# Graph attention on one core: the masks of the first four adjacency tiles written by GpSimd from plain loads instead of by adding DMAs

## The chip, the cores and the metric

The kernel runs on one core of one Trainium2 chip. The metric is the device time of one execution in microseconds (us).

## What is computed

Eight batches of 1,024 nodes with 128 features, and for each batch an int32 adjacency matrix of 1,024 x 1,024. The general function has four edge types, each with its own vector `a_k`; the data here hold only 0 (no edge) and 1 (edge), so `a_0` alone matters, and the kernel has a second, general path at its end that runs only where a check of the rows says that it must.

```python
e_k = einsum('bid,bjd->bij', h * a_k[:, 0], h)          # for k = 0..3
e_k = leaky_relu(e_k, 0.2)
scores = where(adj == 1, e_0, -9e15)                    # adj == 2, 3, 4 likewise with e_1, e_2, e_3
alpha = softmax(scores, axis=-1)
out = layernorm(x + einsum('bij,bjd->bid', alpha, h))   # h is x
```

## The kernel before

**Tiles and steps.** A tile is 128 rows of one batch's scores (128 x 1,024). There are 64 tiles, 8 in a batch, and all five engines run one hand-written list of steps s = 0, 1, 2, ...; no planner reorders it. In step s TensorE makes the scores of tile s (`scores`, L503 to L533: three products of split operands, L523, for the columns at and right of the diagonal; the columns left of it are transposes of tiles that are done, L531). ScalarE copies them (L722), VectorE applies the leaky slope (`leak`, L816), then the mask. TensorE transposes the probabilities two steps later (`turn`, L547), ScalarE copies the two halves out (L740), VectorE makes the low part of the second half (`split_low_probs`, L901), and the matmuls of `mix` follow in groups of four tiles from step 6 on, with GpSimd's `split_late` (L365, L367) and `split_x` (L381, L383) making their operands.

**Mask.** `edges` has 8 slots of one tile in bf16 (`RA = 8`): 0 where there is an edge and -1 where there is none. `mask_old` (L830) handles the columns left of the diagonal and `mask_new` (L842) the others; both read the tile's slot, scale it by a huge number and take the row's extreme along. L842 reads two tensors of SBUF (`leaky` and `edges`), L830 one (the scores come from PSUM). ScalarE's exponential (`exp`, L730) follows. VectorE's order in a step is `leak`, `mask_old`, `mask_new`, the low parts.

**How a slot is filled.** The slot is first set to -1 and then the adjacency's int32 rows are added to it by a DMA that converts and accumulates (`accum_op=ALU.add`), which GpSimd issues (`add_edges(q)`, L332 to L337, for the pair q of tiles 2q and 2q+1). The first eight slots are set by engines: slots 0 and 1 by VectorE (L905, L906), the others by GpSimd (L344). From pair 4 on the slot is cleared by a DMA out of `no_edges` (L278), issued by SyncE once the pair's masks have been read, and `add_edges` waits for that.

**The start.** SyncE issues the two halves of batch 0's x (L266), then batch 1's x (L268) and three small vectors (L270). GpSimd issues the adding DMAs of tiles 0 and 1 (L340, L342), sets the slots 2 to 7 and `no_edges`, and then issues pairs 1, 2 and 3 in a row (L346 to L349):

```python
for q in range(1, RA // 2):
    if q == 1:
        pool.wait_ge(x_loaded[1], 16)
    add_edges(q)
```

so that pair 1 is issued when batch 1's x has landed. The buffer `adj_sb` (int32, two tiles) is used by the general path alone.

Of the kernel before, what the change touches and what calls it, by code (L numbers as in the profile page):

```python
# [34 lines left out]
ALU = mybir.AluOpType  # L35
# [17 lines left out]
def gat_residual_norm(nc, x, adj, a_0, a_1, a_2, a_3, out):  # L53
# [16 lines left out]
    LATE = G // 2  # L70
    MIX_ORDER = (0, 1, 4, 5, 6, 7, 2, 3)
    OLD = TB - 1
    RA, AHEAD = 8, 4
    XS, X_AHEAD = 4, 13

    with ExitStack() as ctx:
        def sb(name, shape, dt=F32):
            return ctx.enter_context(nc.sbuf_tensor(name, shape, dt))
# [6 lines left out]

        edges = sb("edges", [P, RA, N], BF16)
        no_edges = sb("no_edges", [P, 2, N], BF16)
        adj_sb = sb("adj_sb", [P, 2, N], I32)
        leaky = sb("leaky", [P, P * TB * (TB + 1) // 2])
        masked = sb("masked", [P, 2, N])  # L90
        probs = sb("probs", [P, 2, N])
# [39 lines left out]
        aux = psum("aux", [P, HALF])  # L131

        adj_loaded = [sem(f"adj_loaded{i}") for i in range(RA // 2)]
        adj_first_loaded = sem("adj_first_loaded")
        a_loaded = sem("a_loaded")
        a_rest_loaded = sem("a_rest_loaded")
        x_first_loaded = [sem(f"x_first_loaded{i}") for i in range(2)]
# [2 lines left out]
        last_stored = sem("last_stored")  # L140
        consts_ready = sem("consts_ready")
        consts_step = sem("consts_step")
        first_cleared = sem("first_cleared")
        cleared = [sem(f"cleared{i}") for i in range(RA // 2)]
        no_edges_ready = sem("no_edges_ready")
        xT_ready = sem("xT_ready")
# [74 lines left out]
        def x_nth(n):  # L221

            return n // XS + (n % XS > 0)

        def x_turned_in(s):

            n, half = s // TB + 1, s % TB // G
            return [(n, half)] if s % G == 1 and n < B else []
# [32 lines left out]
        @block.sync  # L261
        def _(sp):
            for slot in range(2):
                sp.sem_inc(stored[slot], 16)
            for half in range(2):
                sp.dma_start(x_sb[:, 0, half * G:(half + 1) * G], x_b[0][:, half * G:(half + 1) * G]) \  # L266
                    .then_inc(x_first_loaded[half], 16)
            sp.dma_start(x_sb[:, 1], x_b[1]).then_inc(x_loaded[1], 16)  # L268
            for k, a in ((1, a_1), (2, a_2), (3, a_3)):
                sp.dma_start(a_sb[:, k:k + 1], a).then_inc(a_rest_loaded, 16)  # L270
            sp.wait_ge(no_edges_ready, 1)

            def step(s):
                if s % 2 == 0 and s + RA < T:

                    sp.wait_ge(masked_ready, s + 2)
                    slot = s // 2 % (RA // 2)
                    sp.dma_start(edges[:, 2 * slot:2 * slot + 2], no_edges[:]).then_inc(cleared[slot], 16)  # L278
                n, at = divmod(s + X_AHEAD, TB)
                if at == 0 and n < B:  # L280

                    if n >= XS:
                        sp.wait_ge(y_ready, TB * (n - XS + 1))
                    sp.dma_start(x_sb[:, n % XS], x_b[n]).then_inc(x_loaded[n % XS], 16)
                g, at = divmod(s - STORE, G)
                if at == 0 and 0 <= g < LAST_G - 1:

                    sp.wait_ge(normed_ready, g + 1)
                    sp.dma_start(out_g[g], normed[:, g % 2]).then_inc(stored[g % 2], 16)

            steps(step)
            sp.wait_ge(normed_ready, LAST_G)
            sp.dma_start(out_g[LAST_G - 1], normed[:, (LAST_G - 1) % 2]).then_inc(last_stored, 16)
            for pair in range(2):

                k = slice(2 * pair, 2 * pair + 2)
                sp.wait_ge(normed_ready, LAST_G + 1 + pair)
                sp.dma_start(out_g[LAST_G][:, k], normed[:, LAST_G % 2, k]).then_inc(last_stored, 16)
            for slot in range(2):
                sp.wait_ge(stored[slot], 16 * (LAST_G // 2) + 16)  # L300
            sp.wait_ge(last_stored, 16 * 3)

            def load_x(b):
                sp.wait_ge(g_done, b * TB + 1)
                sp.sem_inc(g_turn["sp"], 1)
                sp.dma_start(x_sb[:, 0], x_b[b]).then_inc(g_x_loaded, 16)

            def tile(n):
                sp.wait_ge(g_done, n + 1)
                sp.sem_inc(g_turn["sp"], 1)  # L310
                sp.dma_start(adj_sb[:, 0], adj_t[n]).then_inc(g_loaded, 16)
                sp.dma_start(g_rows, x_t[n]).then_inc(g_loaded, 16)
                sp.wait_ge(g_normed_ready, n + 1)
                sp.sem_inc(g_turn["sp"], 1)
                sp.dma_start(out_t[n], normed[:, 0, 0]).then_inc(g_stored, 16)
                sp.wait_ge(g_stored, n * 16 + 16)
                sp.sem_inc(g_done, 1)

            sp.sem_inc(g_done, 1)
            general(sp, load_x, tile)  # L320

        @block.gpsimd
        def _(pool):
# [5 lines left out]
            nc.gpsimd.affine_select(out=ident[:], in_=ident[:], compare_op=ALU.not_equal, fill=1.0, base=0,  # L329
                                    pattern=[[-1, P]], channel_multiplier=1).then_inc(consts_ready, 1)  # L330

            def add_edges(q):  # L332

                slot = q % (RA // 2)
                pool.wait_ge(cleared[slot], 16 * (q // (RA // 2) + 1))
                nc.gpsimd.dma_start(edges[:, 2 * slot:2 * slot + 2], adj_p[q], accum_op=ALU.add) \  # L336
                    .then_inc(adj_loaded[slot], 16)  # L337

            pool.wait_ge(first_cleared, 1)
            nc.gpsimd.dma_start(edges[:, 0], adj_p[0][:, 0], accum_op=ALU.add).then_inc(adj_first_loaded, 16)  # L340
            pool.wait_ge(cleared[0], 16)
            nc.gpsimd.dma_start(edges[:, 1], adj_p[0][:, 1], accum_op=ALU.add).then_inc(adj_loaded[0], 16)  # L342
            for q in range(1, RA // 2):
                nc.gpsimd.memset(edges[:, 2 * q:2 * q + 2].bitcast(F32), NO_EDGES).then_inc(cleared[q], 16)  # L344
            nc.gpsimd.memset(no_edges[:].bitcast(F32), NO_EDGES).then_inc(no_edges_ready, 1)
            for q in range(1, RA // 2):  # L346
                if q == 1:
                    pool.wait_ge(x_loaded[1], 16)
                add_edges(q)  # L349

            def split_low_u(n, half):

# [450 lines left out]
        def _(dve):  # L803
# [14 lines left out]

            def mask_old(t):
                J, slot = t % TB, t % 2  # L820
                if t == 0:
                    dve.wait_ge(adj_first_loaded, 16)
                else:
                    dve.wait_ge(adj_loaded[t // 2 % (RA // 2)], 16 * (t // RA + 1))
                if t >= 2:

                    dve.wait_ge(probs_ready, t - 1)
                if J:
                    old = slice(0, J * P)
                    nc.vector.tensor_tensor_reduce(masked[:, slot, old], S[:, slot, old], edges[:, t % RA, old],  # L830
                                                   -BIG, 3e38, ALU.add, ALU.min, oldmin[:, slot:slot + 1]) \
                        .then_inc(old_masked, 1)
# [69 lines left out]
                                        probsT_hi[:, g % 2, :, i].bitcast(F32), ALU.subtract) \  # L902
                    .then_inc(probsT_lo_ready, 1)

            nc.vector.memset(edges[:, 0].bitcast(F32), NO_EDGES).then_inc(first_cleared, 1)  # L905
            nc.vector.memset(edges[:, 1].bitcast(F32), NO_EDGES).then_inc(cleared[0], 16)  # L906
            dve.wait_ge(xT_ready, 2)
            nc.vector.tensor_copy(h_hi[:, 0, HALF:N], turned[:, 1]).then_inc(first_h_right_ready, 1)
            dve.wait_ge(a_loaded, 16)
# [128 lines left out]
```

## Time and profile before

| | us |
|---|---|
| median of 3 runs (270.93 to 271.57) | 271.45 |
| the profiled execution, its own time | 271.1 |
| its span in the trace | 269.2 |

| engine | busy us | share of the span |
|---|---|---|
| TensorE (PE) | 253.4 | 94% |
| VectorE (DVE) | 239.3 | 89% |
| GpSimd (POOL) | 216.8 | 81% |
| ScalarE (ACT) | 212.1 | 79% |

The mean granted clock of TensorE is 0.981 of full speed. The adding DMAs (the queue q0) take 56.6% of the 16 DMA engines' time over the span, all other DMAs (q1) 25.1%. In the rows, a time in brackets is how long the engine sat idle before the instruction, with what released it; `SPq` marks a DMA issued by SyncE.

### The profile page before, as it was taken

What the parts mean: (1) busy time and instruction counts of PE and PEld (TensorE: products, weight loads), DVE (VectorE), ACT (ScalarE), POOL (GpSimd) and SP (SyncE); (2) the same over time, 40 slices, a digit from 0 to 9 for tenths busy, and PEclk for the clock granted to TensorE, in tenths of its full rate; (3) what the DMA queues carried; (4) which work ended last, traced back from release to release, by engine and by line L of the source; (5) the groups of instructions that cost most, each with busy time, mean ns of one, the idle gap of its engine ahead of it and who ended that gap; (6) DMA issues with size and microseconds to landing.
All of it is one profiled execution on the core that took longest, in us unless ns stands there. A gap on an engine that the chain in (4) does not pass through costs nothing.

```text
span 269.2 us, 5013 instructions
## 1 busy us (share of the span) xinstructions
PE 253.4 (94%) x1557; PEld 210.4 (78%) x1557; DVE 239.3 (89%) x609; ACT 212.1 (79%) x385; POOL 216.8 (81%) x291
## 2 busy tenths in 40 slices
PE   7956999999999999999999999999999999999990
PEld 6745788788878788787878788787878788778770
DVE  2947979897889999899989999899999999999564
ACT  3584989888797979887898979987898979778610
POOL 8253586958979998999989998999989998967572
PEclk9995999999999999999999999999999999999997
DMA  5689999899689999899898999899898889920112
GB/s 138 96 92 184 192 220 182 142 150 221 125 143 181 166 168 176 154 216 183 170 156 174 164 165 183 155 222 175 174 157 167 122 139 195 100 60 4 39 41 78
DMA packets 30154, 40.17 MB, mean 149 GB/s; under 512 B 1968, under 2 KB 18352, under 8 KB 30128
## 3 DMA queue, kind: packets, MB, share of 16 engines
q0 software_dynamic: 8720, 16.78, 56.6%
q1 hardware_dynamic: 21264, 23.07, 25.1%
q8 instruction: 13, 0.21, 0.3%
q14 instruction: 13, 0.11, 0.1%
q10 hardware_dynamic: 144, 0.00, 0.0%
HBM read 37.75 MB, written 4.19 MB: 156 GB/s over the span
## 4 chain that ended last, share of the span: by engine, by line
PE 75%; DVE 10%; DMA 7%; issue 5%; ACT 1%; SPq 0%; DVEq 0%
PE turned L547 18%; PE S L523 16%; PE mix L574 9%; PE S L531 8%; PE mix L582 6%; PE mix L580 6%; PE mix L581 6%; DMA x_sb<-in_x_dram 4%; DMA edges<-in_adj_dram 3%; DVE probsT_lo L901 3%; DVE masked L842 2%; PE aux L613 2%; PE aux L484 2%; DVE masked L830 1%; PE S L574 1%
## 5 line engine op out<-in xcount | busy, mean ns | idle before, releaser
L547 PE MATMUL turned<-ident,probs 128*128 128x128 f32 x512 | 78.0, 276 | 6.2 <-DVE probsT_lo L901 4.3
L730 ACT ACTIVATE probs<-masked,negmax 128x1024 f32<-128x1024 f32 x64 | 73.2, 1144 | 11.2 <-DVE negmax L842 11.0
L547 PEld LDWEIGHTS turned<-ident,probs 128*128 128x128 f32 x512 | 62.1, 142 | 24.6 <-DVE probsT_lo L901 10.0
L842 DVE CUSTOM_DVE_ANT_0 masked<-leaky,edges,oldmin 128x896 f32<-128x896 f32 (+6 forms) x56 | 62.5, 1117 | 1.3
L722 ACT ACTIVATE leaky<-S 128x896 f32<-128x896 f32 (+7 forms) x63 | 40.8, 647 | 20.8 <-PE S L531 15.6
L901 DVE TENSOR_TENSOR probsT_lo<-turned,probsT_hi 128x512 fp32r<-128x512 f32 x64 | 43.8, 684 | 9.3 <-ACT probsT_hi L740 9.0
L816 DVE SCALAR_TENSOR_TENSOR leaky<-S,leaky 128x896 f32<-128x896 f32 (+7 forms) x63 | 45.7, 725 | 4.0 <-ACT leaky L722 4.0
L336 POOL DMA_DIRECT2D edges<-in_adj_dram x31 | 37.5, 1257 | 11.8 <-DMA edges<-no_edges 6.8
L740 ACT CAST probsT_hi<-turned 128x512 fp32r<-128x512 f32 x64 | 38.4, 600 | 5.6 <-PE turned L547 5.1
L367 POOL TENSOR_TENSOR late_lo<-probsT,late_hi 128x512 fp32r<-128x512 f32 x30 | 39.9, 1331 | 2.5
L830 DVE CUSTOM_DVE_ANT_0 masked<-S,edges 128x128 f32<-128x128 f32 (+6 forms) x56 | 38.1, 680 | 3.8 <-DMA edges<-in_adj_dram 3.8
L365 POOL TENSOR_SCALAR late_hi<-probsT 128x512 fp32r<-128x512 f32 x30 | 29.5, 983 | 13.4 <-ACT probsT L740 10.5
L740 ACT COPY probsT<-turned 128x512 f32<-128x512 f32 x64 | 37.0, 578 | 0.3 <-PE turned L547 0.3
L531 PE MATMUL S<-ident,leaky 128*128 128x128 f32 x224 | 34.4, 276 | 0.3 <-DVE leaky L816 0.3
L523 PE MATMUL S<-h_hi,u_hi 128*128 128x256 f32 (+3 forms) x94 | 32.4, 399 | 0.0
L531 PEld LDWEIGHTS S<-ident,leaky 128*128 128x128 f32 x224 | 27.1, 142 | 3.2 <-DVE leaky L816 0.5
L574 PE MATMUL mix<-probsT,x_sb 128*128 128x512 f32 x60 | 28.2, 593 | 0.0
L523 PE MATMUL S<-h_lo,u_hi 128*128 128x256 f32 (+3 forms) x94 | 27.6, 347 | 0.0
L523 PE MATMUL S<-h_hi,u_lo 128*128 128x256 f32 (+3 forms) x94 | 27.5, 346 | 0.0
L422 POOL TENSOR_SCALAR normed<-y,negmean,rstd 128x128 f32<-128x128 f32 x56 | 25.4, 464 | 1.5
L580 PE MATMUL mix<-probsT_hi,x_lo 128*128 128x512 f32 x60 | 26.1, 435 | 0.0
L355 POOL TENSOR_TENSOR u_lo<-u_sb,u_hi 128x512 fp32r<-128x512 f32 x14 | 20.6, 1472 | 4.8 <-ACT u_sb L711 4.8
(95 smaller groups left out, 482.2 us busy)
## 6 DMA issues: line engine op xcount, KB each, us to landing
edges<-in_adj_dram POOLq DMA_DIRECT2D x31, 512.0 KB, 8.4
edges<-no_edges SPq DMA_DIRECT2D x28, 512.0 KB, 4.1
out_dram<-normed SPq DMA_DIRECT2D x15, 256.0 KB, 3.7
x_sb<-in_x_dram SPq DMA_DIRECT2D x7, 512.0 KB, 6.7
x_sb<-in_x_dram SPq DMA_DIRECT2D x2, 256.0 KB, 3.4
edges<-in_adj_dram POOLq DMA_DIRECT2D x2, 256.0 KB, 8.6
out_dram<-normed SPq DMA_DIRECT2D x2, 128.0 KB, 2.2
a_sb<-in_L_gnn_a_dram SPq DMA_DIRECT2D x3, 0.5 KB, 8.5
```

The lines of the kernel that those rows point to most:

```text
L523: mm = nc.tensor.matmul(S[:, slot, c0:c1], u[:, b, rows], h[:, b, c0:c1], start=(n == 0), stop=(n == 2))
L531: mm = nc.tensor.transpose(S[:, slot, K * P:(K + 1) * P], leaky_cols(K, J * P, (J + 1) * P), ident[:])
L547: mm = nc.tensor.transpose(turned[:, half, k * P:(k + 1) * P], probs[:, t % 2, j * P:(j + 1) * P], ident[:])
L574: return nc.tensor.matmul(to, x_sb[:, g // 2 % XS, j], probsT[:, g % 2, j, rows], start=(j == 0), stop=False)
L580: nc.tensor.matmul(to, x_low, hi, start=False, stop=False)
L722: nc.scalar.mul(leaky_cols(J, J * P, N), S[:, t % 2, J * P:N], 1.0 / BIG).then_inc(copied, 1)
L730: nc.scalar.activation(probs[:, t % 2], masked[:, t % 2], ACT.Exp, bias=negmax[:, c:c + 1], scale=-1.0, accum_out=rowsum[:, c:c + 1]).then ...
L740: nc.scalar.copy(to[:, g % 2, :, k * P:(k + 1) * P], turned[:, half].rearrange("p (j i) -> p j i", j=G)).then_inc(done, 1)
L816: nc.vector.scalar_tensor_tensor(out=kept, in0=S[:, t % 2, J * P:N], scalar=SLOPE / BIG, in1=kept, op0=ALU.mult, op1=ALU.max).then_inc(lea ...
L830: nc.vector.tensor_tensor_reduce(masked[:, slot, old], S[:, slot, old], edges[:, t % RA, old], -BIG, 3e38, ALU.add, ALU.min, oldmin[:, slo ...
L842: nc.vector.tensor_tensor_reduce(masked[:, slot, new], leaky_cols(J, J * P, N), edges[:, t % RA, new], -BIG, oldmin[:, slot:slot + 1] if J ...
L901: nc.vector.tensor_tensor(probsT_lo[:, g % 2, :, i], turned[:, 1].rearrange("p (j i) -> p j i", j=G), probsT_hi[:, g % 2, :, i].bitcast(F3 ...
```

## The change

Tiles 0 to 3 no longer come by adding DMAs. SyncE loads their int32 rows as they are into `adj_sb`, now four tiles large: tile 0 between the two x loads, tile 1 and the pair of tiles 2 and 3 behind batch 1's x. GpSimd writes each mask with one `tensor_scalar` (`make_mask`), (adj - 1) x 1 in int32 to bf16. VectorE's two memsets and GpSimd's of slots 2 and 3 are gone, as is the wait for `x_loaded[1]`. The tiles 1 and 3 also wait for a count of masks that VectorE has finished. Adding DMAs begin with pair 2, whose issue stands behind the mask of tile 0; pair 3's stands behind the mask of tile 1. The function `adj_nth` counts a slot's uses without the first round where the slot was filled by GpSimd.

```diff
--- before.py
+++ after.py
@@ -70,7 +70,7 @@
     LATE = G // 2
     MIX_ORDER = (0, 1, 4, 5, 6, 7, 2, 3)
     OLD = TB - 1
-    RA, AHEAD = 8, 4
+    RA, AHEAD, STAGED = 8, 4, 4
     XS, X_AHEAD = 4, 13
 
     with ExitStack() as ctx:
@@ -85,7 +85,7 @@
 
         edges = sb("edges", [P, RA, N], BF16)
         no_edges = sb("no_edges", [P, 2, N], BF16)
-        adj_sb = sb("adj_sb", [P, 2, N], I32)
+        adj_sb = sb("adj_sb", [P, STAGED, N], I32)
         leaky = sb("leaky", [P, P * TB * (TB + 1) // 2])
         masked = sb("masked", [P, 2, N])
         probs = sb("probs", [P, 2, N])
@@ -131,7 +131,6 @@
         aux = psum("aux", [P, HALF])
 
         adj_loaded = [sem(f"adj_loaded{i}") for i in range(RA // 2)]
-        adj_first_loaded = sem("adj_first_loaded")
         a_loaded = sem("a_loaded")
         a_rest_loaded = sem("a_rest_loaded")
         x_first_loaded = [sem(f"x_first_loaded{i}") for i in range(2)]
@@ -140,7 +139,8 @@
         last_stored = sem("last_stored")
         consts_ready = sem("consts_ready")
         consts_step = sem("consts_step")
-        first_cleared = sem("first_cleared")
+        staged = [sem(f"staged{i}") for i in range(3)]
+        mask_ready = sem("mask_ready")
         cleared = [sem(f"cleared{i}") for i in range(RA // 2)]
         no_edges_ready = sem("no_edges_ready")
         xT_ready = sem("xT_ready")
@@ -222,6 +222,10 @@
 
             return n // XS + (n % XS > 0)
 
+        def adj_nth(q):
+
+            return q // (RA // 2) + (q % (RA // 2) >= STAGED // 2)
+
         def x_turned_in(s):
 
             n, half = s // TB + 1, s % TB // G
@@ -265,7 +269,10 @@
             for half in range(2):
                 sp.dma_start(x_sb[:, 0, half * G:(half + 1) * G], x_b[0][:, half * G:(half + 1) * G]) \
                     .then_inc(x_first_loaded[half], 16)
+            sp.dma_start(adj_sb[:, 0], adj_p[0][:, 0]).then_inc(staged[0], 16)
             sp.dma_start(x_sb[:, 1], x_b[1]).then_inc(x_loaded[1], 16)
+            sp.dma_start(adj_sb[:, 1], adj_p[0][:, 1]).then_inc(staged[1], 16)
+            sp.dma_start(adj_sb[:, 2:4], adj_p[1]).then_inc(staged[2], 16)
             for k, a in ((1, a_1), (2, a_2), (3, a_3)):
                 sp.dma_start(a_sb[:, k:k + 1], a).then_inc(a_rest_loaded, 16)
             sp.wait_ge(no_edges_ready, 1)
@@ -329,24 +336,29 @@
             nc.gpsimd.affine_select(out=ident[:], in_=ident[:], compare_op=ALU.not_equal, fill=1.0, base=0,
                                     pattern=[[-1, P]], channel_multiplier=1).then_inc(consts_ready, 1)
 
+            def make_mask(t):
+
+                pool.wait_ge(staged[min(t, 2)], 16)
+                if t % 2:
+                    pool.wait_ge(masked_ready, t // 2 + 1)
+                nc.gpsimd.tensor_scalar(edges[:, t], adj_sb[:, t], -1.0, 1.0, ALU.add, ALU.mult).then_inc(mask_ready, 1)
+
             def add_edges(q):
 
                 slot = q % (RA // 2)
-                pool.wait_ge(cleared[slot], 16 * (q // (RA // 2) + 1))
+                pool.wait_ge(cleared[slot], 16 * adj_nth(q))
                 nc.gpsimd.dma_start(edges[:, 2 * slot:2 * slot + 2], adj_p[q], accum_op=ALU.add) \
                     .then_inc(adj_loaded[slot], 16)
 
-            pool.wait_ge(first_cleared, 1)
-            nc.gpsimd.dma_start(edges[:, 0], adj_p[0][:, 0], accum_op=ALU.add).then_inc(adj_first_loaded, 16)
-            pool.wait_ge(cleared[0], 16)
-            nc.gpsimd.dma_start(edges[:, 1], adj_p[0][:, 1], accum_op=ALU.add).then_inc(adj_loaded[0], 16)
-            for q in range(1, RA // 2):
+            for q in range(STAGED // 2, RA // 2):
                 nc.gpsimd.memset(edges[:, 2 * q:2 * q + 2].bitcast(F32), NO_EDGES).then_inc(cleared[q], 16)
             nc.gpsimd.memset(no_edges[:].bitcast(F32), NO_EDGES).then_inc(no_edges_ready, 1)
-            for q in range(1, RA // 2):
-                if q == 1:
-                    pool.wait_ge(x_loaded[1], 16)
-                add_edges(q)
+            make_mask(0)
+            add_edges(STAGED // 2)
+            make_mask(1)
+            add_edges(STAGED // 2 + 1)
+            make_mask(2)
+            make_mask(3)
 
             def split_low_u(n, half):
 
@@ -818,10 +830,10 @@
 
             def mask_old(t):
                 J, slot = t % TB, t % 2
-                if t == 0:
-                    dve.wait_ge(adj_first_loaded, 16)
+                if t < STAGED:
+                    dve.wait_ge(mask_ready, t + 1)
                 else:
-                    dve.wait_ge(adj_loaded[t // 2 % (RA // 2)], 16 * (t // RA + 1))
+                    dve.wait_ge(adj_loaded[t // 2 % (RA // 2)], 16 * adj_nth(t // 2))
                 if t >= 2:
 
                     dve.wait_ge(probs_ready, t - 1)
@@ -902,8 +914,6 @@
                                         probsT_hi[:, g % 2, :, i].bitcast(F32), ALU.subtract) \
                     .then_inc(probsT_lo_ready, 1)
 
-            nc.vector.memset(edges[:, 0].bitcast(F32), NO_EDGES).then_inc(first_cleared, 1)
-            nc.vector.memset(edges[:, 1].bitcast(F32), NO_EDGES).then_inc(cleared[0], 16)
             dve.wait_ge(xT_ready, 2)
             nc.vector.tensor_copy(h_hi[:, 0, HALF:N], turned[:, 1]).then_inc(first_h_right_ready, 1)
             dve.wait_ge(a_loaded, 16)
```

GpSimd's queue at the start, of before and of the change: after the constants, up to the first issue of a step. L340, L342 and L336 before, L350 now, are the adding DMAs.

```order
L340 DMA edges<-in_adj_dram 128x1024 [waits first_cleared]
L342 DMA edges<-in_adj_dram 128x1024 [waits cleared0]
L344 MEMSET edges 128x1024 x3
L345 MEMSET no_edges 128x1024
L336 DMA edges<-in_adj_dram 128x2x1024 [waits cleared1,x_loaded1]
L336 DMA edges<-in_adj_dram 128x2x1024 [waits cleared2]
L336 DMA edges<-in_adj_dram 128x2x1024 [waits cleared3]
L355 TENSOR_TENSOR u_lo<-u_sb,u_hi 128x512 [waits u_ready]
L336 DMA edges<-in_adj_dram 128x2x1024 [waits cleared0]
```

```order
L354 MEMSET edges 128x1024 x2
L355 MEMSET no_edges 128x1024
L344 TENSOR_SCALAR edges<-adj_sb 128x1024 [waits staged0]
L350 DMA edges<-in_adj_dram 128x2x1024 [waits cleared2]
L344 TENSOR_SCALAR edges<-adj_sb 128x1024 [waits masked_ready,staged1]
L350 DMA edges<-in_adj_dram 128x2x1024 [waits cleared3]
L344 TENSOR_SCALAR edges<-adj_sb 128x1024 [waits staged2]
L344 TENSOR_SCALAR edges<-adj_sb 128x1024 [waits masked_ready,staged2]
L367 TENSOR_TENSOR u_lo<-u_sb,u_hi 128x512 [waits u_ready]
L350 DMA edges<-in_adj_dram 128x2x1024 [waits cleared0]
```

Three of the five adding DMAs ahead of `u_lo` are gone; four `tensor_scalar` have come, and the issues of pairs 2 and 3 stand between them, the first of them no longer behind `x_loaded1`. The issue of pair 4 (slot 0) is behind `u_lo` in both.

SyncE's queue at the start, of before and of the change:

```order
L266 DMA x_sb<-in_x_dram 128x4x128 x2
L268 DMA x_sb<-in_x_dram 128x8x128
L270 DMA a_sb<-in_L_gnn_a_dram 128x1 x3
L278 DMA edges<-no_edges 128x2048 [waits masked_ready,no_edges_ready]
L278 DMA edges<-no_edges 128x2048 [waits masked_ready]
```

```order
L270 DMA x_sb<-in_x_dram 128x4x128 x2
L272 DMA adj_sb<-in_adj_dram 128x1024
L273 DMA x_sb<-in_x_dram 128x8x128
L274 DMA adj_sb<-in_adj_dram 128x1024
L275 DMA adj_sb<-in_adj_dram 128x2x1024
L277 DMA a_sb<-in_L_gnn_a_dram 128x1 x3
L285 DMA edges<-no_edges 128x2048 [waits masked_ready,no_edges_ready]
L285 DMA edges<-no_edges 128x2048 [waits masked_ready]
```

Three loads of adjacency have come ahead of the small vectors and of the first clearing DMA of `edges`, and one of them ahead of batch 1's x.

## Rows read from the trace of the kernel before

**Rows 1.** The page, busy time of each engine over the span.
```profile
PE 253.4 (94%) x1557; PEld 210.4 (78%) x1557; DVE 239.3 (89%) x609; ACT 212.1 (79%) x385; POOL 216.8 (81%) x291
```

**Rows 2.** Timeline, 0 to 14 us: start us, us, engine, line, operation, [idle before].
```profile
1.72 1.10 POOL L340 DMA_DIRECT2D edges<-in_adj_dram  x1 [0.24 <-issue]
1.91 0.50 SPq L268 DMA_DIRECT2D x_sb<-in_x_dram  x1
...
3.07 3.40 POOL L344 MEMSET edges<- 128x1024 f32 x3
...
10.92 1.22 DVE L842 CUSTOM_DVE_ANT_0 masked<-leaky,edges 128x1024 f32<-128x1024 f32 x1 [0.18 <-DVE leaky L810]
...
12.37 3.69 POOL L336 DMA_DIRECT2D edges<-in_adj_dram  x3 [5.00 <-DMA x_sb<-in_x_dram]
...
13.52 0.28 DVE L830 CUSTOM_DVE_ANT_0 masked<-S,edges 128x128 f32<-128x128 f32 x1
```

**Rows 3.** Timeline, 14 to 40 us, the steps of tiles 1 to 5.
```profile
13.95 1.15 DVE L842 CUSTOM_DVE_ANT_0 masked<-leaky,edges,oldmin 128x896 f32<-128x896 f32 x1
...
15.20 10.07 SPq L278 DMA_DIRECT2D edges<-no_edges  x2
...
18.37 0.73 ACT L722 ACTIVATE leaky<-S 128x640 f32<-128x640 f32 x1
20.33 0.42 DVE L830 CUSTOM_DVE_ANT_0 masked<-S,edges 128x256 f32<-128x256 f32 x1 [3.75 <-DMA edges<-in_adj_dram]
...
21.97 1.15 ACT L730 ACTIVATE probs<-masked,negmax 128x1024 f32<-128x1024 f32 x1 [2.86 <-DVE negmax L842]
...
22.59 1.11 PE L547 MATMUL turned<-ident,probs 128*128 128x128 f32 x4 [3.81 <-DVE probsT_lo L901]
...
24.18 1.20 POOL L336 DMA_DIRECT2D edges<-in_adj_dram  x1 [5.29 <-DMA edges<-no_edges]
...
25.88 0.60 ACT L722 ACTIVATE leaky<-S 128x512 f32<-128x512 f32 x1 [1.54 <-PE S L531]
```

**Rows 4.** Windows: us, busy us (count) of each engine, PEclk, DMA share, GB/s.
```profile
12.00:14.00 2.00, 2.00 (x17) 1.84 (x16) 1.50 (x6) 2.00 (x4) 1.63 (x3) 1.00 0.00 0
...
20.25:22.50 2.25, 0.00 (x0) 0.00 (x0) 2.03 (x6) 0.53 (x1) 0.00 (x0) 0.50 1.05 238
22.50:27.00 4.50, 4.41 (x18) 4.01 (x19) 3.23 (x8) 2.89 (x6) 2.66 (x3) 0.50 1.08 155
```

**Rows 5.** The chain in order of time: start us, us, what.
```profile
23.70 1.28 PE S L523 x3
24.98 0.87 PE S L531 x4
...
52.85 0.69 PE S L523 x3
53.53 0.44 PE S L531 x4
```

**Rows 6.** GpSimd by line and form: count, busy us, mean ns of one.
```profile
L367 POOL TENSOR_TENSOR late_lo<-probsT,late_hi 128x512 fp32r<-128x512 f32 x30 | 39.9, 1331 | 2.5
...
L381 POOL TENSOR_SCALAR x_hi<-x_sb 128x768 fp32r<-128x768 f32 x8 | 7.3, 917 | 0.6
```

**Rows 7.** DMA queues and landings, from 1.2, from 3, from 12.3 and from 16 us.
```profile
x_sb<-in_x_dram SPq DMA_DIRECT2D x2, 256.0 KB, 3.4
...
q1 hardware_dynamic: 661, 0.33, 109.5%
...
edges<-in_adj_dram POOLq DMA_DIRECT2D x1, 512.0 KB, 7.9
...
q0 software_dynamic: 115, 0.24, 95.7%
```

**Rows 8.** Timeline at 94 us, the step of tile 22.
```profile
93.92 2.56 DVE L842 CUSTOM_DVE_ANT_0 masked<-leaky,edges,oldmin 128x256 f32<-128x256 f32 x1
93.93 1.68 POOL L355 TENSOR_TENSOR u_lo<-u_sb,u_hi 128x512 fp32r<-128x512 f32 x1
```


## The prediction

> **What bounds the kernel now.** I read the page first, then the chain of waits, then the timeline of the start. The page shows TensorE busy 94% of the span [rows 1], and from 31 us on the chain of waits runs almost wholly over its matmuls: what is lost or won before that point is lost or won at the end, as long as nothing else becomes late. Before that point there is one large hole. The reader should look at VectorE's `mask_old` of tile 2 (L830, 20.33 us): it sat idle for 3.75 us until the adding DMA had landed [rows 3]. VectorE had been free since 16.58 (20.33 less 3.75). That DMA was issued at 12.37, after GpSimd had waited 5.00 us for batch 1's x [rows 2], and took 7.9 us to land [rows 7]. Behind the hole stands a second loss. TensorE waited 3.81 us for `probsT_lo` [rows 3], and by 20.25 us its clock is granted at 0.50 of full speed, the 1.2 GHz level, until 27 us [rows 4]. Three L523 then take 1.28 us and four L531 0.87; the same tile of the next batch, at full clock, takes 0.69 and 0.44 [rows 5]. ScalarE waits 1.54 us for them at tile 4 (L722 at 25.88) [rows 3].
>
> **Part by part.** (1) *When do the int32 tiles land?* The halves of batch 0's x are issued as before; the second, issued by 1.4, lands after 3.4 us, at 4.8 [rows 7]. The SyncE queue moves 0.33 MB in a microsecond when alone (661 packets, 109.5%) [rows 7], so each 0.52 MB takes 1.6 us. No adding DMA is in flight then. I take the x rows' rate for the longer adjacency rows: tile 0 at 6.4, batch 1's x at 8.0 (it was 12.1), tile 1 at 9.6, tiles 2 and 3 at 12.8. Three more issues on SyncE at 0.50 us each [rows 2] delay only the small vectors, which are needed at the end of the kernel; the first clearing DMA waits for a mask until 15.2 anyway [rows 3].
>
> (2) *GpSimd's queue.* Issuing two DMAs (1.72 to 3.07) goes, and so does one of four large memsets, so the queue is at the first mask by about 5.1 and waits for tile 0 until 6.4. No row shows an int32 to bf16 `tensor_scalar`. From below I bound it by a memset of the same size: four follow one another about 0.9 us apart [rows 2]. From above by the two-input L367, 1.331 us for 512 columns, so 2.66 [rows 6]. The nearest row is the one-input L381, 0.917 us for 768 columns [rows 6], hence 1.2 us, and that I take. Mask 0: 6.4 to 7.6, needed by L842 at 10.92, 3.3 us to spare. Pair 2's issue follows, 1.2 us as L336 takes. Mask 1 waits for tile 0's finished mask, 12.15 (10.92 + 1.22): 12.15 to 13.35. It is needed at 13.52 [rows 2], so this one has 0.2 us to spare and costs nothing at 1.2. Behind it on GpSimd stand pair 3's issue (to 14.55), mask 2, mask 3 and `u_lo`.
>
> (3) *Mask 2 against L842.* L842 of tile 1 runs from 13.95 to 15.1 [rows 3]. That a two-input L842 and GpSimd get in each other's way is seen at 93.92: an L842 of only 256 columns took 2.56 us beside a `u_lo` of 1.68 [rows 8]. So mask 2 ends between 15.75 (no conflict) and 16.3 (held until 15.1), and VectorE wants it at 16.58. The stall of 3.75 us goes. Mask 3 ends at 17.0 to 17.5 and may hold L842 of tile 2, due at 17.2, by up to 0.3. The Trainium skill names the same sharing ("GPSIMD Engine Reference", section Key points: GpSimd shares its SBUF interfaces with VectorE, and contends with VectorE instructions that have two SBUF inputs); by that rule L830 and L816, with one SBUF input each, would run beside a mask at their usual time.
>
> (4) *What is late next.* L830 of tile 2 at 16.6; `probsT_lo` and the transposes that wait for it follow 2.26 us later as they do now (20.33 to 22.59 [rows 3]): 18.9, followed by 0.6 us for the transposes at full clock. But ScalarE is busy with tile 3's L722 from 18.37 to 19.1 [rows 3], so exponential 2 starts at 19.1, 2.9 us earlier than 21.97, and not 3.75. It and the two copies behind it take 2.37 us (21.97 to 24.34, where the wait of 1.54 ahead of 25.88 begins), so ScalarE is free for L722 of tile 4 at 21.47. TensorE, if its clock stays at full, is done with what L722 waits for at 18.9 + 0.6 + 0.69 + 0.44 = 20.6, ahead of it. L722 of tile 4 thus moves from 25.88 to 21.47: 4.4 us. The two ways of counting agree: 3.75, less 0.9 that ScalarE keeps, plus the 1.54 that TensorE cost it at half clock. VectorE comes to the same point at 22.05, after L722. I take off 0.1 for mask 3's conflict: **4.3 us**.
>
> (5) *Afterwards.* Pair 2 is issued at 7.6 instead of behind 12.37, pair 3 at 13.4. Tiles 4 to 7 are needed from 23 us; the adding queue moves 0.12 MB in a microsecond (0.24 MB from 16 to 18 [rows 7]), 4.4 us for a pair, so both are there by 21. The clear for pair 4 took 8.9 us (15.20 to 24.1 [rows 3]) behind three queued pairs; now one pair is in its way. It is earlier by more than the steps are. One pair fewer is added in the crowded start, at 4.4 us of DMA time, and a plain load is cheaper. VectorE's two memsets lay beside the wait for x: nothing.
>
> The profiled execution took 271.1 us, its span 269.2; less 4.3 that is 266.8. The median is 0.35 above it, so the forecast is 271.45 - 4.3 = 267.15, said as 267.2.
>
> **The rivals.** (A) *The pair of tiles 2 and 3 loses its turn to pair 2's adding DMA.* For: the clearing DMA issued at 15.20 had no packet moved from 16 to 18, when the adding queue held 95.7% [rows 7], and landed only after pair 1 was in. Against: here the plain load is in progress from 9.6, and pair 2, issued at 7.6, moves from about 9.6 too (of pair 1, issued at 12.37, nothing moved before 14: DMA share 0.00 [rows 4]). If it loses the whole turn it lands 4.4 us later, at 17.2; mask 2 ends at 18.4, 1.8 late, mask 3 holds L842 by 0.7 more, and with the longer gap the clock may fall after all (1.5). Gain 0.5 to 2.0: 269.5 to 271.0. The Trainium skill ("DMA: Bandwidth & Descriptors", section Queues, rings and completion order) has the DMA engines take turns between queues a whole packet of some 9 to 17 descriptors at a time; by that rule the loss of a turn is what this rival says, its size again the adding queue's share above.
>
> (B) *The clock falls all the same*, since TensorE still rests from 17.0 to 18.2. ScalarE's slack of 0.9 covers part: gain 2.8 to 3.5, about 268.3.
>
> (C) *Slower: a mask takes longer than 2.4 us.* Let it take d. Mask 1 ends at 12.15 + d, L842 of tile 1 at 13.7 + d, mask 2 at 13.7 + 2d, mask 3 at 13.7 + 3d, and L842 of tile 2, shut out by both, starts only then. Now it starts at 20.9, so the change loses from d = 2.4 on. At the upper bound of 2.66 it starts at 21.7 and the time is 272.2; at 3.5 it would be 275. For: no row has this conversion. Against: the one-input row of L381 is at half that.
>
> (D) *No difference*: the won time waits at a later place, for instance for pair 4 or for GpSimd's operands of `mix` at step 6. Against: the chain from 31 us on shows no wait for them. 271.2.
>
> **How the numbers follow.** Forecast 0.60 (266.5 to 267.9), A 0.15, B 0.12, C 0.07, D 0.06. A measurement of this kernel can tell 0.3%, 0.8 us, from no change. Faster by more than that: the forecast, B, and four fifths of A, 0.84. Within it: D and a fifth of A, with a tenth of C: 0.10. Slower: the rest, 0.06. The range for 8 in 10 holds the forecast, B and half of A: 266.2 to 270.0.
>
> **What would show it.** Right: L830 of tile 2 at 16.5 to 16.9 with no idle time before it; four `tensor_scalar` of 1.0 to 1.4 us on GpSimd; tiles 2 and 3 landed by 13.5; PEclk 1.00 from 20 to 27; L722 of tile 4 near 21.5; the matmuls from 31 us on the same, some 4.3 us earlier. Wrong: a wait of VectorE for GpSimd's mask at tile 1 or 2, an L842 stretched at 17 us, a load of 8 us for tiles 2 and 3, or a new idle stretch of TensorE after 25 us.

## The result, and the profile after

The change makes the kernel faster, but by little more than a third of what was forecast. Its median is 269.94 us over 10 runs (268.74 to 271.11) against 271.49 us for the kernel before (10 runs, 270.93 to 271.84): a ratio of 0.9943, 95% interval 0.9919 to 0.9967, or 1.55 us, where the forecast had 4.3. The profiled execution took 269.93 us, its span 267.8. Its runs spread over 2.4 us, those of before over 0.9. No difference below reaches 2%; a kernel is called faster where its whole interval lies below 1.

The masks of the first steps, from the timeline (start us, us, engine, line; in the changed kernel L842 is `mask_old`, L854 `mask_new`, L828 `leak`, L344 the new mask on GpSimd):

```profile
7.78 1.04 POOL L344 TENSOR_SCALAR edges<-adj_sb 128x1024 bf16<-128x1024 int32 x1 [3.62 <-DMA adj_sb<-in_adj_dram]
...
12.31 1.04 POOL L344 TENSOR_SCALAR edges<-adj_sb 128x1024 bf16<-128x1024 int32 x1 [2.13 <-DVE negmax L854]
...
13.51 0.28 DVE L842 CUSTOM_DVE_ANT_0 masked<-S,edges 128x128 f32<-128x128 f32 x1
...
13.94 2.61 DVE L854 CUSTOM_DVE_ANT_0 masked<-leaky,edges,oldmin 128x896 f32<-128x896 f32 x1
...
14.10 1.50 POOL L344 TENSOR_SCALAR edges<-adj_sb 128x1024 bf16<-128x1024 int32 x1
...
16.72 1.04 POOL L344 TENSOR_SCALAR edges<-adj_sb 128x1024 bf16<-128x1024 int32 x1 [1.11 <-DVE negmax L854]
...
17.95 0.41 DVE L842 CUSTOM_DVE_ANT_0 masked<-S,edges 128x256 f32<-128x256 f32 x1
...
19.07 1.60 POOL L367 TENSOR_TENSOR u_lo<-u_sb,u_hi 128x512 fp32r<-128x512 f32 x1 [1.31 <-ACT u_sb L723]
...
23.36 0.60 ACT L734 ACTIVATE leaky<-S 128x512 f32<-128x512 f32 x1 [0.72 <-PE S L543]
```

Read against [rows 2, 3]: mask 0 and mask 1 took 1.04 us each. Mask 0 started at 7.78 instead of 6.4, as tile 0's rows landed late, and had time to spare; mask 1 started at 12.31, as forecast. L842 of tile 2 waits for nothing any more, and its idle time of 3.75 us is gone. Yet it starts at 17.95, not at 16.6. The row to look at is L854 of tile 1: 2.61 us, where the same instruction had taken 1.15. Mask 2 starts at 14.10, beside it, and takes 1.50 instead of 1.04. The loss of 1.46 us stands in VectorE's own busy time, not in any wait.

The loads, from the DMA view of the issues between 4.0 and 4.5 us (KB, us to landing):

```profile
adj_sb<-in_adj_dram SPq DMA_DIRECT2D x1, 1024.0 KB, 9.0
```

Issued at 4.11, the pair of tiles 2 and 3 landed at 13.1, near the forecast's 12.8.

Windows of the same trace (us, then busy us of PE, PEld, DVE, ACT, POOL, PEclk, DMA share, GB/s), to be read against [rows 4]:

```profile
16.00:18.00 2.00, 0.32 (x3) 0.08 (x1) 2.00 (x5) 1.40 (x3) 1.04 (x1) 1.00 1.08 126
20.00:21.50 1.50, 1.01 (x9) 0.73 (x7) 1.50 (x3) 1.50 (x3) 0.67 (x1) 1.00 1.04 303
21.50:24.50 3.00, 3.00 (x14) 2.70 (x13) 2.39 (x6) 2.28 (x6) 0.58 (x1) 0.50 0.28 111
```

TensorE is almost idle from 16 to 18 us, since the last transpose of tile 3's scores waits for `leak` of tile 2 on a VectorE that is late, and at 21.5 its clock falls to 0.50 as it did before. L734 of tile 4 (L722 before) starts at 23.36 instead of the 21.47 of the forecast.

Then there is a step far behind the start. Tile 11 in the changed kernel:

```profile
50.31 1.21 POOL L350 DMA_DIRECT2D edges<-in_adj_dram  x1
...
50.79 2.29 DVE L854 CUSTOM_DVE_ANT_0 masked<-leaky,edges,oldmin 128x640 f32<-128x640 f32 x1
...
51.11 1.29 POOL L393 TENSOR_SCALAR x_hi<-x_sb 128x768 fp32r<-128x768 f32 x1
```

and in the kernel before, in whose trace L842 is `mask_new` and L381 `x_hi`:

```profile
52.61 1.22 POOL L336 DMA_DIRECT2D edges<-in_adj_dram  x1
...
53.10 1.13 DVE L842 CUSTOM_DVE_ANT_0 masked<-leaky,edges,oldmin 128x640 f32<-128x640 f32 x1
...
53.41 1.50 POOL L381 TENSOR_SCALAR x_hi<-x_sb 128x768 fp32r<-128x768 f32 x1
```

The three stand in the same order, 0.49 and 0.31 us apart before and 0.48 and 0.32 after. Alone the VectorE mask takes 0.88 us and `x_hi` 0.83. In the trace of before it is mostly GpSimd's operation that is stretched (1.50, VectorE 1.13), in the other mostly VectorE's (2.29, GpSimd 1.29). The exponential of each tile, read off ScalarE's timeline, tells where the kernel stands: 2.51 us ahead of before at tile 3, 2.31 at tile 10, 1.38 at tile 11, 1.82 at tiles 16 to 29, and 2.06 at tile 63, the last.

The span, though, is shorter by 1.4 us only. The missing 0.65 us lie behind the last instruction that the profile shows, before and then after the change (the spans end at 269.2 and 267.8):

```profile
265.93 0.15 DVE L980 CAST verdict<-aux 1x1 int32<-1x1 f32 x1 [0.28 <-PE aux L654]
```

```profile
263.87 0.14 DVE L990 CAST verdict<-aux 1x1 int32<-1x1 f32 x1 [0.28 <-PE aux L666]
```

From the start of this cast to the end of the span it is 3.27 us before and 3.93 after. The same holds for every trace below: 3.23 to 3.30 us in the six kernels without the int32 loads, 3.90 to 3.96 in the eight with them. The change costs 0.65 us there; what takes it is not shown, as no instruction is recorded in that stretch.

### The profile page after: what moved, and what is told of

It is laid out like the page before. It is cut to its first block, busy times and chain, and to the rows that moved or that the text cites. A ratio compares the mean times of both kernels' runs of the same rounds, so it can differ in the third digit from the quotient of the medians.

```text
span 267.8 us, 5015 instructions
## 1 busy us (share of the span) xinstructions
PE 252.9 (94%) x1557; PEld 210.5 (79%) x1557; DVE 240.2 (90%) x607; ACT 211.9 (79%) x385; POOL 217.3 (81%) x291
## 4 chain that ended last, share of the span: by engine, by line
PE 73%; DVE 12%; issue 7%; ACT 5%; DMA 1%; DVEq 0%; SPq 0%; ACTq 0%
PE turned L559 16%; PE S L535 16%; PE mix L586 8%; PE S L543 8%; PE mix L594 5%; PE mix L592 5%; PE mix L593 5%; DVE masked L854 3%; DVE probsT_lo L913 3%; ACT probs L742 2%; PE aux L625 2%; PE aux L496 2%; DVE masked L842 1%; PE S L586 1%; DMA x_sb<-in_x_dram 1%
## 5 line engine op out<-in xcount | busy, mean ns | idle before, releaser
L742 ACT ACTIVATE probs<-masked,negmax 128x1024 f32<-128x1024 f32 x64 | 73.4, 1147 | 10.2 <-DVE negmax L854 10.1
L854 DVE CUSTOM_DVE_ANT_0 masked<-leaky,edges,oldmin 128x896 f32<-128x896 f32 (+6 forms) x56 | 64.7, 1156 | 1.3
L734 ACT ACTIVATE leaky<-S 128x896 f32<-128x896 f32 (+7 forms) x63 | 40.9, 649 | 19.5 <-PE S L543 14.4
L828 DVE SCALAR_TENSOR_TENSOR leaky<-S,leaky 128x896 f32<-128x896 f32 (+7 forms) x63 | 45.7, 725 | 4.0 <-ACT leaky L734 3.9
L379 POOL TENSOR_TENSOR late_lo<-probsT,late_hi 128x512 fp32r<-128x512 f32 x30 | 40.7, 1357 | 2.5
L350 POOL DMA_DIRECT2D edges<-in_adj_dram x30 | 36.5, 1216 | 3.3 <-DMA edges<-no_edges 3.3
L842 DVE CUSTOM_DVE_ANT_0 masked<-S,edges 128x128 f32<-128x128 f32 (+6 forms) x56 | 38.0, 679 | 0.0
L377 POOL TENSOR_SCALAR late_hi<-probsT 128x512 fp32r<-128x512 f32 x30 | 27.8, 925 | 11.4 <-ACT probsT L752 11.4
```

Source lines behind the costliest of these rows:

```text
L379: nc.gpsimd.tensor_tensor(late_lo[:, k], whole, late_hi[:, k].bitcast(F32), ALU.subtract) \
L734: nc.scalar.mul(leaky_cols(J, J * P, N), S[:, t % 2, J * P:N], 1.0 / BIG).then_inc(copied, 1)
L742: nc.scalar.activation(probs[:, t % 2], masked[:, t % 2], ACT.Exp, bias=negmax[:, c:c + 1], scale=-1.0, accum_out=rowsum[:, c:c + 1]).then ...
L828: nc.vector.scalar_tensor_tensor(out=kept, in0=S[:, t % 2, J * P:N], scalar=SLOPE / BIG, in1=kept, op0=ALU.mult, op1=ALU.max).then_inc(lea ...
L854: nc.vector.tensor_tensor_reduce(masked[:, slot, new], leaky_cols(J, J * P, N), edges[:, t % RA, new], -BIG, oldmin[:, slot:slot + 1] if J ...
```

## The experiments

The theory is that a GpSimd operation beside the two-input mask (`mask_new`) can stretch it, and that the start lost 1.5 us to that, part of the rest to the clock, and part to the same meeting in later steps. Rivals: the DMA traffic, a clock that decides alone, or a sum that was wrong behind tile 2. The ratios are to the kernel before, with the 95% interval. Names of tiles count from 0.

### When mask 2 starts

`m2_after_mask1`:

```diff
-                if t % 2:
-                    pool.wait_ge(masked_ready, t // 2 + 1)
+                if t:
+                    pool.wait_ge(masked_ready, (t + 2) // 2)
```

> The mask of tile 2 waits, like that of tile 3, until VectorE has finished the mask of tile 1. Theory (a running GpSimd operation holds the two-input L854, and the 1.46 us that L854 of tile 1 lost came from mask 2 started at 14.10): L854 of tile 1 back to 1.15 us, mask 2 from 15.2 to 16.2, L842 of tile 2 at 16.6 instead of 17.95, mask 3 ends at 17.3 and may hold L854 of tile 2 by a few tenths. Tile 4's exponential 1.0 to 1.9 us earlier than in the change, time 1 to 1.9 us below the change's. Rival (the loss is the DMA traffic or the clock, not the meeting of the two): L854 of tile 1 stays near 2.6 us, time as the change's, 269.9.

Measured: 269.59 us (0.9923, 0.990 to 0.9945). Its timeline:

```profile
13.87 1.15 DVE L854 CUSTOM_DVE_ANT_0 masked<-leaky,edges,oldmin 128x896 f32<-128x896 f32 x1
...
15.20 2.05 POOL L344 TENSOR_SCALAR edges<-adj_sb 128x1024 bf16<-128x1024 int32 x2 [0.74 <-DVE negmax L854]
...
16.41 0.41 DVE L842 CUSTOM_DVE_ANT_0 masked<-S,edges 128x256 f32<-128x256 f32 x1
...
16.98 1.08 DVE L854 CUSTOM_DVE_ANT_0 masked<-leaky,edges,oldmin 128x768 f32<-128x768 f32 x1
...
17.54 1.66 POOL L367 TENSOR_TENSOR u_lo<-u_sb,u_hi 128x512 fp32r<-128x512 f32 x1 [0.29 <-ACT u_sb L723]
...
24.29 1.84 DVE L854 CUSTOM_DVE_ANT_0 masked<-leaky,edges,oldmin 128x512 f32<-128x512 f32 x1
24.30 1.29 POOL L393 TENSOR_SCALAR x_hi<-x_sb 128x768 fp32r<-128x768 f32 x1
```

L854 of tile 1 is back at 1.15 us and L842 of tile 2 starts at 16.41: this part of the theory holds, and the DMA traffic was not it. But the total fell by 0.35 us only, within the error and not the 1 to 1.9 expected. The profile shows two reasons. The clock fell 2 us earlier, at 19.5, and at 24.3 L854 of tile 4 met `x_hi` and took 1.84 us instead of 0.75. At 17.54 `u_lo` started while L854 was half done, and there it was `u_lo` that was stretched (1.66 against 1.27), VectorE hardly.

`m23_each_waits`, in which each of the masks t = 1 to 3 waits for tile t-1 (`pool.wait_ge(masked_ready, t)`):

> Mask t waits until VectorE has finished tile t-1, for t = 1, 2 and 3. Theory: no mask meets an L854; mask 3 runs from 18.2 to 19.3, in time for L842 of tile 3, but u_lo behind it starts at 19.3 and can meet L854 of tile 3. Time between that of m2_after_mask1 and 1 us above it. Rival (the clock decides): no difference between the two, both at the change's time.

Measured: 269.27 us (0.9914, 0.9889 to 0.994). It can't be told apart from `m2_after_mask1`. In the profiled execution of this one (268.27) the clock stayed at 1.00 throughout, and tile 4's exponential came 4.62 us ahead of before, as the forecast wanted; tile 7's was 3.64 ahead, for the L854 of tiles 5, 6 and 7 took 1.06, 1.36 and 0.97 us beside `x_hi`, `late_lo` and `late_hi` (0.62, 0.48 and 0.35 alone).

`no_mask23`:

```diff
+            nc.gpsimd.memset(edges[:, 2:4].bitcast(F32), 0.0).then_inc(all_edges, 1)
             make_mask(0)
 ...
-            make_mask(2)
-            make_mask(3)
```

> Leaves out the masks of tiles 2 and 3: their slots are set to 0 (every edge present) by a memset at 4 to 5 us, while their int32 loads stay. Theory: no GpSimd operation stands beside L854 of tile 1, the whole stall of 3.75 us goes, tile 4's L734 at 21.5 as forecast, time 267.0 to 267.8; whatever is above that is lost in later steps. Rival (the forecast's sum was wrong behind tile 2): L842 of tile 2 at 16.6, but tile 4's L734 not before 23.

This kernel leaves out the adjacency of tiles 2 and 3, so its output is not the function's; only its time is read. Measured: 268.87 us (0.9899, 0.9871 to 0.9927), not the 267.0 to 267.8 of the theory. Against before in the same comparison it is 2.9 us. So even without these two masks 1.4 us of the forecast are missing, of which 0.65 lie behind the last instruction. L842 of tile 2 started at 16.42 and L734 of tile 4 at 21.98, half a microsecond after the forecast's, with a clock that had fallen; then came:

```profile
24.05 1.89 DVE L856 CUSTOM_DVE_ANT_0 masked<-leaky,edges,oldmin 128x512 f32<-128x512 f32 x1
...
24.11 1.29 POOL L393 TENSOR_SCALAR x_hi<-x_sb 128x768 fp32r<-128x768 f32 x1
```

Here L856 is `mask_new`. The rival of this run, a wrong sum as far as tile 4, is right by half a microsecond. In this execution (269.35, half a microsecond above the median) tile 3's exponential is 3.89 us ahead of before, tile 4's 2.88, tile 10's 2.93 and tile 11's 2.00, where `mask_new` took 2.29 us as in the change.

### The clock and x's operands

`m23_keep_clock` is `m23_each_waits` with:

```diff
+                if s == 3:
+                    keep_busy(9)
                 if 0 <= s - TURN < T:
                     turn(s - TURN, 0)
```

> m23_each_waits with nine idle transposes of the identity (1.1 us) on TensorE in step 3, in the rest of 1.2 us that TensorE has between 17.0 and 18.2 us. Theory (part of the shortfall is the clock, which the rest lets fall at 20 us in some executions): PEclk 1.00 from 16 to 30 us in the profile, and a time 0.3 to 1 us below m23_each_waits, with less spread. Rival (the clock is without weight): the same time.

Measured: 268.47 us (0.9894, 0.9859 to 0.9929). PEclk is 1.00 in every window from 16 to 30 us of its profile, and the mean clocks of its six runs are 0.990 to 0.994, where `m23_each_waits` had 0.983 to 0.993. It is 0.8 us below it by the medians and 0.5 by the ratios, as expected in size, but the intervals overlap widely: on its own this pair does not show what the clock is worth.

`m23_early_x` calls `split_x(0)` ahead of mask 0 and no longer in step 5:

```diff
+            split_x(0)
             make_mask(0)
 ...
-                if s < T and s % TB == 5:
+                if TB < s < T and s % TB == 5:
```

> m23_each_waits with the split of batch 0's x (x_hi, x_lo) taken from step 5 to GpSimd's idle time before mask 0. Theory (steps 4 and 5 lose about 1 us where these two meet L854): L854 of tiles 4 and 5 at 0.75 and 0.62 us, tile 7's exponential 0.5 to 1 us earlier than in m23_each_waits (35.96), time 268.3 to 268.8. If x_lo ends after 7.8 it holds mask 0 back, without harm up to 10.9. Rival (that time is lost to TensorE from step 6 on anyway): the exponential of tile 4 earlier, that of tile 7 the same.

Measured: 267.84 us (0.9867, 0.9834 to 0.9901), 1.4 us below `m23_each_waits` (1.3 by the ratios), more than expected. In its profile L855 (`mask_new`) of tile 4 is back at its time alone:

```profile
25.46 0.75 DVE L855 CUSTOM_DVE_ANT_0 masked<-leaky,edges,oldmin 128x512 f32<-128x512 f32 x1
```

That of tile 5 takes 1.02, stretched by `late_hi` instead. The profiled execution (269.56) was the slowest of its six: its clock fell at 20 us, and tile 0's exponential already came 0.8 us late, which it did not in the next kernel with the same edit. So its exponential of tile 7, at 37.04, doesn't answer the question.

`m23_early_x_clock` has both edits:

> m23_early_x with the nine idle transposes of m23_keep_clock. Theory (the two losses add up): PEclk 1.00 from 16 to 30 us; tile 7's exponential at 35.2 in an execution whose x lands as usual, and the forecast's 4.3 us kept to the end: 267.0 to 267.8. Rival: as m23_early_x, 267.8 or more.

Measured: 267.45 us (0.9854, 0.9829 to 0.988), five runs from 267.09 to 267.59. That is 3.9 us below before in the same comparison: nearly the forecast's 4.3. In its profile tile 7's exponential is 4.90 us ahead of before, the last tile's 4.56: more than the forecast. The stretch behind the last instruction takes 0.65 of that back.

### The clock alone, with the stall left in

`before_clock_kept` is the kernel before with 9 idle transposes ahead of the first `turn` of step 3 and 28 ahead of the second:

> The kernel before, with idle transposes on TensorE in step 3, 9 in the rest of 1.2 us and 28 in the wait of 3.8 us for probsT_lo: the stall of VectorE stays, the clock does not fall. Theory (the clock term of the forecast, 1.5 us): PEclk 1.00 from 16 to 30 us, L722 of tile 4 at 24.3 instead of 25.88, of which tile 7 on keeps 0.5 to 1.5: time 270.0 to 271.0. Rival (the clock is without weight): 271.5.

Measured: 271.92 us (1.0025, 1.0002 to 1.0047): not faster, if anything slower, and above the 270.0 to 271.0 expected. Yet PEclk stood at 1.00 from 16 to 30 us of the profiled execution, which at 273.53 us was the slowest of the twelve. Its timeline (L726 is L722 of before, L846 `mask_new`):

```profile
24.62 0.60 ACT L726 ACTIVATE leaky<-S 128x512 f32<-128x512 f32 x1 [0.25 <-PE S L531]
...
27.31 1.81 POOL L383 TENSOR_TENSOR x_lo<-x_sb,x_hi 128x768 fp32r<-128x768 f32 x1
27.34 2.33 DVE L846 CUSTOM_DVE_ANT_0 masked<-leaky,edges,oldmin 128x512 f32<-128x512 f32 x1
...
30.33 0.66 PE L547 MATMUL turned<-ident,probs 128*128 128x128 f32 x4 [2.10 <-DVE probsT_lo L905]
```

L726 of tile 4 came at 24.62, 1.26 us ahead of [rows 3]; so much was the clock worth there. Then L846 of tile 4, 0.75 us by itself, met `x_lo` and took 2.33, and TensorE sat idle for 2.10 us. Behind that rest the clock fell after all, as this window shows (the columns as above):

```profile
32.00:34.00 2.00, 2.00 (x9) 1.80 (x8) 2.00 (x5) 1.55 (x3) 1.92 (x3) 0.50 1.12 157
```

By tile 6 the gain had turned into a loss of 2.4 us. This trace shows what shifting the start can do: a step that was clear of GpSimd's operation moves into it. How often it does is not shown. Four of the twelve executions, this one among them, have a mean clock of 0.984 to 0.986 and took 272.87 to 273.53 us; the other eight, at 0.990 to 0.996, have a median of 271.8, still not below the kernel before, and no trace tells where they lose it.

### The meeting in the steady state

`before_u_waits`, in the kernel before:

```diff
                 pool.wait_ge(u_ready, 2 * n + half - 1)
+                if half:
+                    pool.wait_ge(masked_ready, TB * n - 1)
```

> The kernel before, where GpSimd's u_lo of the second half waits until VectorE has finished the mask of its step. Theory (a GpSimd operation that starts beside a two-input L842 holds it): the L842 of 256 columns, 1.88 us in the mean, comes down to 0.5, and VectorE's busy time by 7 to 10 us; the chain shows TensorE still at work in that place, so the time falls by 0 to 3 us only, 268.5 to 271.5. Rival (L842 is slow there for another reason, a wait for data): its mean stays near 1.88.

Measured: 270.04 us (0.9954, 0.9934 to 0.9974). The place of [rows 8], with the `u_lo` behind it (L844 is `mask_new`, L357 `u_lo`):

```profile
94.08 0.48 DVE L844 CUSTOM_DVE_ANT_0 masked<-leaky,edges,oldmin 128x256 f32<-128x256 f32 x1
...
94.73 1.27 POOL L357 TENSOR_TENSOR u_lo<-u_sb,u_hi 128x512 fp32r<-128x512 f32 x1 [0.27 <-DVE negmax L844]
```

2.56 us have become 0.48, and `u_lo` itself takes 1.27 instead of 1.68. The mean of the 256-column mask went from 1.883 to 0.592 us and VectorE's busy time from 239.3 to 230.2 us. Nine microseconds less on VectorE bring 1.3 in the total: from 30 to 240 us of the trace of before TensorE is busy 209.7 of 210 us.

`before_u_x_wait` adds `pool.wait_ge(masked_ready, TB * n + 6)` ahead of `x_lo`:

> before_u_waits, and x_lo of each batch also waits until VectorE has finished the mask of its step. Theory: the L842 of 384 columns goes from 1.42 us to 0.65 to 0.8 (x_hi can still meet it), time as before_u_waits or up to 1 us less; GpSimd gets later by about 1 us in steps 5 to 7, which costs something if TensorE then waits for late_lo. Rival: its mean stays near 1.42.

Measured: 269.99 us (0.9948, 0.9927 to 0.9968). The mean of the 384-column mask is 0.624 us, a little below the 0.65 to 0.8 expected, but that of the 256-column one rose again, to 1.172: GpSimd's next operations, now later, moved into the next mask. The total is that of `before_u_waits`.

### Was the adjacency's way in needed at all?

`before_no_x_wait`:

```diff
             for q in range(1, RA // 2):
-                if q == 1:
-                    pool.wait_ge(x_loaded[1], 16)
                 add_edges(q)
```

> The kernel before, with pair 1's adding DMA no longer behind batch 1's x. Theory (the stall at tile 2 is that wait of 5 us and the adding DMA's 7.9 us): pair 1 is issued at 7.4 behind tiles 0 and 1 in the same queue, and lands at 15 to 18; batch 1's x, already starved, lands later than 12.1, perhaps at 14 to 16, and the wait moves to TensorE's transposes of x at step 1. Time 269 to 272. Rival (the adding DMAs' own rate is the limit): pair 1 lands at 20 as before and the time is 271.5.

Measured: 268.41 us (0.9881, 0.9847 to 0.9914), faster than the 269 to 272 expected. Tile 2's `mask_old` (L828 here) has no idle time before it:

```profile
17.37 0.41 DVE L828 CUSTOM_DVE_ANT_0 masked<-S,edges 128x256 f32<-128x256 f32 x1
```

Pair 1 landed at 16.7 (issued at 6.65, 10.0 us), ahead of it; all of this execution is 0.9 us late from tile 0 on. Batch 1's x took 10.4 us to land, 10.2 before, and no wait of TensorE for it appears, against the expectation. One deleted wait does at least as much as the whole change.

`all_three` is `m23_early_x_clock` with the wait of `u_lo`; `before_three` is `before_no_x_wait` with the nine idle transposes and the wait of `u_lo`, without any int32 load:

> m23_early_x_clock, and u_lo of the second half waits for the mask of its step. Theory: 0.5 to 1.4 us below m23_early_x_clock, as before_u_waits is below before; 266.0 to 267.2, faster than every kernel so far. Rival: no gain on top, since TensorE bounds those steps.

> Without the change: before_no_x_wait with the nine idle transposes and with the wait of u_lo. Theory (the int32 loads were one way of two to take the stall away, and the rest is the same in both): within 0.7 us of all_three, 266.3 to 267.5. Rival (the plain loads are worth more, since fewer adding DMAs run at the start): 1 us or more above all_three.

Measured: `all_three` 266.42 us (0.983, 0.9801 to 0.9859), `before_three` 266.63 us (0.9831, 0.9805 to 0.9857). `all_three` is 1.0 us below `m23_early_x_clock` by the medians and 0.65 by the ratios, the size expected, but the intervals overlap. `all_three` and `before_three` agree within 0.2 us, and both are faster than the kernel before and the change. They are not the same sum: `all_three` also has x's operands early, and in its profile the last tile's exponential is 5.98 us ahead of before, against 4.93 in `before_three`; 0.65 of this difference go again behind the last instruction, which only the kernels with the int32 loads pay. The windows of `all_three`:

```profile
16.00:30.00 14.00, 12.25 (x87) 9.77 (x85) 12.83 (x29) 13.89 (x29) 7.00 (x7) 1.00 1.03 191
30.00:240.00 210.00, 209.49 (x1302) 174.45 (x1301) 192.14 (x503) 181.91 (x331) 183.76 (x237) 1.00 0.89 162
```

PEclk is 1.00 in the first, and VectorE's busy time over the steady state is 192.1 us against 199.9 before, with TensorE's unchanged at 209.5.

## Why the prediction was right and wrong

**The bound and the place of the stall (right).** The stall at tile 2 was 3.75 us, it went, and TensorE's chain carried what was left of the gain nearly to the end (see 5).

**(1) Landings (right for the pair, 1 to 1.4 us too early for the rest).** The pair of tiles 2 and 3 landed at 13.1 against 12.8. Tile 0 landed at 7.7 against 6.4, batch 1's x at 9.3 against 8.0 and tile 1 at 10.6 against 9.6, each with time to spare. Rival A, a lost turn on the DMA engines, didn't happen: pair 2's adding DMA, issued at 8.77, did not hold the load up.

**(2) The price of a mask (right, a little high).** 1.04 us against 1.2; rival C is out. Mask 1 was ready at 13.35 (12.31 + 1.04), as worked out, and L842 of tile 1 started at 13.51 without a wait.

**(3) Mask 2 against L854: the step that failed.** The prediction had GpSimd held by VectorE, until 15.1, and VectorE free of charge; it gave mask 3 0.1 us. It was VectorE that was held: 1.46 us on L854 of tile 1. The row at hand, [rows 8], showed a stretched VectorE instruction, and the text read from it only that the two get in each other's way. Giving mask 2 a wait brought L854 back to 1.15 us. The text also had mask 2 start at 14.55, behind the whole 1.2 us of pair 3's issue; it started at 14.10, 0.16 behind L854. In `m2_after_mask1` `u_lo` started 0.56 us behind the mask of tile 2, and there GpSimd paid, so that the later start might have gone as forecast; that is argued, not shown.

**(4) What is late next (right as worked out, when its condition holds).** The sum had L722 of tile 4 at 21.47, if TensorE keeps its clock. In `all_three` it starts at 21.05. In the change it started at 23.36, 2.31 later: 1.46 is step 3's, and the 0.85 left go with the fallen clock (a difference, not a row). The clock's own term, 1.5, measured 1.26 in `before_clock_kept`. Rival B, that the clock falls all the same, had 0.12, and should have had more: it fell in the profiles of the change, `m2_after_mask1`, `no_mask23` and `m23_early_x`, and stayed up in that of `m23_each_waits`. With step 3 it was no rival but part of the likeliest case.

**(5) Afterwards: the second failure.** That what is won before 31 us is won at the end was argued from a chain that shows no wait for GpSimd. But the meeting of GpSimd and the mask is no wait: it sits in VectorE's busy time, and it depends on tenths of a microsecond. The kernel before happened to pass tiles 4 and 11 with 0.81 and 1.13 us, 0.06 and 0.25 more than alone; shifted, it did not. `no_mask23`, free of steps 2 and 3, still missed 0.75 us of the forecast ahead of the end, and its trace shows both this meeting and the fallen clock; the two are not told apart in it. And 0.65 us more are lost behind the last instruction in every kernel with the change, a place that the prediction did not look at; the cause stays open.

By the medians, against before in each comparison, the gain grew in this order: 1.55 us as changed, 2.5 with every mask behind VectorE's, 2.9 with the clock kept, 3.9 with x's operands also out of step 4's way. The first steps overlap in their intervals, the whole (0.9943 to 0.9854) doesn't. The change against `m23_early_x` (0.9834 to 0.9901) is clear of noise too. The 0.4 us that are left of the 4.3 are within the error, and the 0.65 behind the last instruction would cover them.

That 269.94 lies inside the stated 266.2 to 270.0 is luck: the range reached that far for the sake of rival A, which did not happen.

**Left open.** What decides which of the two engines is held when they start within some tenths of each other. Mostly the one that started first goes through: `late_hi` 0.2 us behind a mask of tile 9 took 1.42 us (0.61 alone) and the mask its usual 1.15. But L854 of tile 1 started 0.16 us ahead of mask 2 and paid, and at tile 11 the mask, ahead by 0.31 in one trace and 0.32 in the other, went through once and paid once. What takes the 0.65 us at the end. And why pair 1 in `before_no_x_wait` didn't delay batch 1's x: only that it did not is shown.

## What to carry to other kernels

When work is put on an engine that shares a path with the one that is waited for, look for instructions on both that take longer beside each other than alone, and ask of each such row which of the two paid; it will stand in busy time and in no list of waits. A gain at the start shifts every later step, and a kernel with such meetings may lose part of it again unless they are ordered: here the waits, the kept clock and the early split of x together were worth 2.3 us (3.9 less 1.55), more than the change by itself. Compare the ends of the two traces as well, behind the last instruction. Before a transfer is replaced by another scheme, try what deleting its wait does: here one line was worth as much as the change.

## What the runs showed of the hardware

- A two-input VectorE mask and a GpSimd operation can exclude each other nearly whole: 0.48 us became 2.56 beside `u_lo` and `late_hi`, 0.75 became 2.33 beside `x_lo` (1.81). Operations with one SBUF input ran beside GpSimd at their usual time: in the changed kernel L828 of tile 1 took 1.09 us beside mask 1, and that of tile 2 0.94 beside mask 3, where L816 of before took 1.09 and 0.95. This agrees with what the Trainium skill says ("GPSIMD Engine Reference", section Key points: contention with VectorE instructions that have two SBUF inputs); the cost, and that either side can pay it, are these rows' own.
- GpSimd turned 1,024 int32 columns into bf16 in 1.04 us.
- In two of the fourteen profiled executions (`before_no_x_wait`, `m23_early_x`) tile 0's exponential came 0.8 to 0.9 us later than in before. The second half of batch 0's x took 4.5 and 3.9 us to land in them, 3.5 in before. `m23_early_x_clock` has the edit of the second and no such delay, so it is part of the spread.
